# Feed-forward stage: squares and rotation one PSUM bank at a time, output projection one step later, token shift in two partition ranges

## The edit

- The squares (ACT) and the rotation products (DVE) are taken bank by bank, q and then k, and each bank has its own count of `f_qk_full`, `f_squared` and `f_turned`; the transposes of q and k wait for their own bank.
- `join_heads` works on `d`, four tiles behind, between `project_v` and the transposes of the probabilities, and writes MIXED instead of V_BANK. The addition to `y` follows it on DVE, now ahead of `sum_squares`.
- The shifted half of `f_h` comes in transfers of 112, 15 and 1 partitions, issued in the last step of the body instead of after its third; the unshifted half is copied by DVE instead of POOL, and the statistics stand behind the reciprocal.
- POOL adds the bias `b2` one step later, and ACT takes the first four exponentials of step 2 behind the copies of q and k.

The diff, with the line numbers of before; changed argument lists of `step` are left out.

```diff
@@ 600
-    f_qk_full, f_squared, f_turned = tile_sem("f_qk_full"), tile_sem("f_squared"), tile_sem("f_turned", 3)
+    f_qk_full, f_squared, f_turned = tile_sem("f_qk_full", 2), tile_sem("f_squared", 2), tile_sem("f_turned", 6)
@@ 614
-    f_h_left, f_shift_loaded = batch_sem("f_h_left"), starting("f_shift_loaded", 32)
+    f_h_left, f_shift_loaded = batch_sem("f_h_left"), starting("f_shift_loaded", 48)
@@ 623
+    SHIFT = 112
@@ 655
-                step(m, rows(0, m), rows(1, m), rows(2, m), rows(3, m), whole(-1), whole(-2), whole(1))
+                step(m, rows(0, m), rows(1, m), rows(2, m), rows(3, m), rows(4, m), whole(-1), whole(-2), whole(1))
@@ 695
+            if m == 3 and ln is not None:
+                half = slice(DIM // 2, DIM)
+                hold(sp, f_x_mid, upto(d.g))
+                hold(sp, f_hn_ready, upto_b(ln.g - 1, LT))
+                rows = y[:, bass.ts(ln.y, LT), half]
+                sp.dma_start(f_h[1:SHIFT + 1, :, half], rows[0:SHIFT, :, :]).then_inc(f_shift_loaded, 16)
+                sp.dma_start(f_h[SHIFT + 1:P, :, half], rows[SHIFT:P - 1, :, :]).then_inc(f_shift_loaded, 16)
+                sp.dma_start(f_h[0:1, 1:LT, half], rows[P - 1:P, 0:LT - 1, :]).then_inc(f_shift_loaded, 16)
@@ 701
-            if m == 2 and ln is not None:
-                half = slice(DIM // 2, DIM)
-                hold(sp, f_x_mid, upto(c.g))
-                hold(sp, f_hn_ready, upto_b(ln.g - 1, LT))
-                rows = y[:, bass.ts(ln.y, LT), half]
-                sp.dma_start(f_h[1:P, :, half], rows[0:P - 1, :, :]).then_inc(f_shift_loaded, 16)
-                sp.dma_start(f_h[0:1, 1:LT, half], rows[P - 1:P, 0:LT - 1, :]).then_inc(f_shift_loaded, 16)
@@ 744
-                hold(pool, f_shift_loaded, 32 * (mlp.g + 2))
+            if m == 1 and mlp is not None:
+                hold(pool, f_shift_loaded, 48 * (mlp.g + 2))
@@ 750
-            if m == 3 and ln is not None:
-                hold(pool, f_x_mid, upto(ln.g * LT + 3))
-                hold(pool, f_hn_ready, upto_b(ln.g - 1, LT))
-                nc.gpsimd.tensor_copy(f_h[:, :, 0:DIM // 2], y[:, bass.ts(ln.y, LT), 0:DIM // 2]).then_inc(f_h_left, 1)
@@ 755
-                pool.wait_ge(f_turned, upto(a.g, 3))
+                pool.wait_ge(f_turned, upto(a.g, 6))
@@ 781
-                pe.wait_ge(f_squared, upto(b.g))
-                pe.wait_ge(f_turned, upto(b.g, 3))
+                pe.wait_ge(f_squared, upto(b.g, 2))
+                pe.wait_ge(f_turned, upto(b.g, 6))
@@ 785
-            mm(ps[:, QK, :], h, f_wqkv[:, a.layer, 0:INNER], start=True, stop=True)
+            mm(ps[:, QK, :], h, f_wqkv[:, a.layer, 0:INNER], start=True, stop=True).then_inc(f_qk_full, 1)
@@ 789
-            pe.wait_ge(f_x_mid, upto(a.g - 4))
-            if a.first:
-                pe.wait_ge(f_v_moved, upto(a.g - 1))
+            pe.wait_ge(f_v_moved, upto(a.g - 1))
@@ 806
-        def mix_values(m, c, mlp):
+        def mix_values(c):
@@ 810
-            pe.wait_ge(f_oT_moved, upto(c.g - 1))
-            if m == 0 and mlp is not None:
-                pe.wait_ge(f_y_done, upto_b(mlp.g - 1))
-            if m == 1 and mlp is not None:
-                pe.wait_ge(f_hnT_moved, upto_b(mlp.g))
+            pe.wait_ge(f_x_mid, upto(c.g - 1))
@@ 827
-            if a is not None:
-                pe.wait_ge(f_squared, upto(a.g))
-                pe.wait_ge(f_turned, upto(a.g, 3))
-            else:
-                pe.wait_ge(f_qT_moved, upto(b.g - 1))
-                pe.wait_ge(f_kT_moved, upto(b.g - 1))
@@ 834
-            for k, full in enumerate((f_qT_full, f_kT_full)):
+            for k, (full, moved) in enumerate(((f_qT_full, f_qT_moved), (f_kT_full, f_kT_moved))):
+                if a is not None:
+                    pe.wait_ge(f_squared, upto(a.g - 1, 2) + k + 1)
+                    pe.wait_ge(f_turned, upto(a.g - 1, 6) + 3 * k + 3)
+                else:
+                    pe.wait_ge(moved, upto(b.g - 1))
@@ 840
-        def join_heads(a, c):
-            if a is not None:
-                pe.wait_ge(f_v_moved, upto(a.g))
-            else:
-                pe.wait_ge(f_x_mid, upto(c.g - 1))
-            pe.wait_ge(f_oT_moved, upto(c.g))
+        def join_heads(m, d, mlp):
+
+            if m == 0 and mlp is not None:
+                pe.wait_ge(f_y_done, upto_b(mlp.g - 1))
+            if m == 1 and mlp is not None:
+                pe.wait_ge(f_hnT_moved, upto_b(mlp.g))
+            if m == 2 and mlp is not None:
+                pe.wait_ge(f_gelued, upto_b(mlp.g, 3))
+            if m == 3 and mlp is not None:
+                pe.wait_ge(f_hid_ready, upto_b(mlp.g, 3))
+            pe.wait_ge(f_oT_moved, upto(d.g))
@@ 847
-                last = mm(ps[:, V_BANK, 0:DIM], f_oT[:, i * P:(i + 1) * P], f_wo[:, c.layer, i, :],
+                last = mm(ps[:, MIXED, 0:DIM], f_oT[:, i * P:(i + 1) * P], f_wo[:, d.layer, i, :],
@@ 851
-        def turn_normed(c, mlp):
-            if c is None:
-                pe.wait_ge(f_y_done, upto_b(mlp.g - 1))
+        def mixed_free(c, d):
+
+            if c is not None:
+                pe.wait_ge(f_oT_moved, upto(c.g))
+            elif d is not None:
+                pe.wait_ge(f_x_mid, upto(d.g))
+
+        def turn_normed(c, d, mlp):
+            mixed_free(c, d)
+            pe.wait_ge(f_y_done, upto_b(mlp.g - 1))
@@ 891
+            if d is not None:
+                join_heads(m, d, mlp)
@@ 897
-                mix_values(m, c, mlp)
+                mix_values(c)
@@ 909
-            if c is not None:
-                join_heads(a, c)
@@ 912
-                turn_normed(c, mlp)
+                turn_normed(c, d, mlp)
@@ 947
-                act.wait_ge(f_qk_full, upto(a.g))
@@ 949
-                nc.scalar.activation(f_sq[:, :], ps[:, QK:QK + 2, :].rearrange("p b n -> p (b n)"),
-                                     ACT.Square).then_inc(f_squared, 1)
+                for k in range(2):
+                    act.wait_ge(f_qk_full, upto(a.g - 1, 2) + k + 1)
+                    nc.scalar.activation(f_sq[:, k * INNER:(k + 1) * INNER], ps[:, QK + k, :],
+                                         ACT.Square).then_inc(f_squared, 1)
@@ 956
-            if s2 is not None:
+            if s2 is not None and m != 2:
@@ 968
+            if s2 is not None and m == 2:
+                exps(s2, 0)
@@ 997
-        qk = ps[:, QK:QK + 2, :].rearrange("p b (h d) -> p b h d", d=DF)
@@ 1011
-            dve.wait_ge(f_squared, upto(a.g))
-            tt(f_rc[:, :].rearrange("p (b h d) -> p b h d", b=2, d=DF), qk,
-               cs[:, 0, :, :].unsqueeze(2).broadcast_to([P, 2, HF, DF]), ALU.mult).then_inc(f_turned, 1)
-            out = f_rs[:, :].rearrange("p (b h d) -> p b h d", b=2, d=DF)
-            for h in range(2):
-                to, src = slice(h * 32, h * 32 + 32), slice((1 - h) * 32, (1 - h) * 32 + 32)
-                tt(out[:, :, :, to], qk[:, :, :, src],
-                   cs[:, 1, :, to].unsqueeze(2).broadcast_to([P, 2, HF, 32]), ALU.mult).then_inc(f_turned, 1)
+            for k in range(2):
+                heads = ps[:, QK + k, :].rearrange("p (h d) -> p h d", d=DF)
+                rc = f_rc[:, k * INNER:(k + 1) * INNER].rearrange("p (h d) -> p h d", d=DF)
+                rs = f_rs[:, k * INNER:(k + 1) * INNER].rearrange("p (h d) -> p h d", d=DF)
+                dve.wait_ge(f_squared, upto(a.g - 1, 2) + k + 1)
+                tt(rc, heads, cs[:, 0, k, :].unsqueeze(1).broadcast_to([P, HF, DF]), ALU.mult).then_inc(f_turned, 1)
+                for h in range(2):
+                    to, src = slice(h * 32, h * 32 + 32), slice((1 - h) * 32, (1 - h) * 32 + 32)
+                    tt(rs[:, :, to], heads[:, :, src],
+                       cs[:, 1, k, to].unsqueeze(1).broadcast_to([P, HF, 32]), ALU.mult).then_inc(f_turned, 1)
@@ 1028
+            hold(dve, f_x_mid, upto(ln.g * LT + 3))
+            nc.vector.tensor_copy(f_h[:, :, 0:DIM // 2], y[:, bass.ts(ln.y, LT), 0:DIM // 2]).then_inc(f_h_left, 1)
+            hold(dve, f_shift_loaded, 48 * (ln.g + 2))
@@ 1030
-            hold(dve, f_shift_loaded, 32 * (ln.g + 2))
@@ 1056
+            if d is not None:
+                dve.wait_ge(f_out_full, upto(d.g))
+                tt(y[:, d.t, :], y[:, d.t, :], ps[:, MIXED, 0:DIM], ALU.add).then_inc(f_x_mid, 1)
@@ 1061
-            if m == 3 and ln is not None:
-                statistics(ln)
@@ 1067
-            if c is not None:
-                dve.wait_ge(f_out_full, upto(c.g))
-                tt(y[:, c.t, :], y[:, c.t, :], ps[:, V_BANK, 0:DIM], ALU.add).then_inc(f_x_mid, 1)
+            if m == 3 and ln is not None:
+                statistics(ln)
```

More of the change, by code:

```diff
@@ L692, in sync_ffn, with step @@
         sp.wait_ge(f_zeros, F_ZEROS * (call + 1))
-        def step(m, a, b, s2, c, ln, mlp, nxt):
+        def step(m, a, b, s2, c, d, ln, mlp, nxt):
+            if m == 3 and ln is not None:
[6 more added lines that the diff above has]
```

(1 more changed line is left out.)

## The program it belongs to

```python
def shift_token(t):
    t1, t2 = jnp.split(t, 2, axis=-1)
    t2 = jnp.pad(t2, ((0, 0), (1, 0), (0, 0)))[:, :-1]
    return jnp.concatenate([t1, t2], axis=-1)

def _layer(x, wqkv, qs, ksc, wo, lg, lb, w1, b1, w2, b2):
    h = shift_token(x)
    q, k, v = jnp.split(h @ wqkv, 3, axis=-1)          # 8 heads of 64
    q, k = l2norm(to_heads(q)) * qs, l2norm(to_heads(k)) * ksc
    q, k = rotary_xpos(q, k)
    o = local_attention(q, k, to_heads(v))             # window 64, looks one window back
    x = x + o.transpose(0, 2, 1, 3).reshape(b, n, INNER) @ wo
    h = shift_token(x)
    mu, var = h.mean(-1, keepdims=True), h.var(-1, keepdims=True)
    h = (h - mu) / jnp.sqrt(var + 1e-05) * lg + lb
    a, g = jnp.split(h @ w1 + b1, 2, axis=-1)
    return x + (a * jax.nn.gelu(g, approximate=False)) @ w2 + b2
```

## Baseline

| what | value |
|---|---|
| time, median of 3 runs | 5037.47 us (5036.53 to 5040.27) |
| the profiled execution: its own time, its span | 5039.37 us, 5037.7 us |
| mean granted TensorE clock over the span | 0.864 |
| first feed-forward stage, 1260 to 2130 us: busy | PE 681.62, DVE 568.04, ACT 533.66, POOL 632.60 us |
| second feed-forward stage, 4140 to 5010 us: busy | PE 686.09, DVE 581.22, ACT 533.97, POOL 634.10 us |
| granted clock in these two stretches | 0.93, 0.93 |

### One profiled run, no edit

How to read it: one execution, slowest core, us unless ns; L and a number is a source line. 1 busy time by engine, 2 the same in 40 slices (tenths; PEclk the granted TensorE clock), 3 DMA queues, 4 the chain that set the end, 5 groups by cost and what they waited for, 6 DMA issues and landing times.

```text
span 5037.7 us, 101534 instructions
## 1 busy us (share of the span) xinstructions
PE 3958.2 (79%) x31924; PEld 2425.0 (48%) x31924; DVE 2871.0 (57%) x5889; ACT 2620.8 (52%) x6422; POOL 1703.7 (34%) x1415
## 2 busy tenths in 40 slices
PE   2999999996688888744666664999999917888886
PEld 1555555553455555522222222777777715555554
DVE  2555555555566676543444443666666656767664
ACT  1555555553566666423333332666666605666664
POOL 0000000000777777523222221111111128777773
PEclk9999999998899999865555555999999959999998
DMA  3222222221101101017999999777777611111111
GB/s 122 78 79 82 78 79 78 84 77 45 44 22 23 24 23 23 16 66 287 382 381 378 381 379 370 260 243 273 242 275 243 227 34 26 23 23 23 23 24 28
DMA packets 373723, 701.02 MB, mean 139 GB/s; under 512 B 53220, under 2 KB 160056, under 8 KB 373608
## 3 DMA queue, kind: packets, MB, share of 16 engines
q1 hardware_dynamic: 329576, 565.25, 32.8%
q0 software_dynamic: 44032, 134.30, 7.3%
HBM read 336.53 MB, written 314.64 MB: 129 GB/s over the span
## 4 chain that ended last, share of the span: by engine, by line
PE 60%; DMA 13%; DVE 7%; issue 7%; POOL 5%; ACT 3%; SPq 1%; DVEq 1%; POOLq 0%; ACTq 0%
DMA rel_k<-b_stage_k 12%; PE ps L332 5%; PE ps L1452 5%; PE ps L340 5%; PE ps L351 5%; PE ps L1461 5%; PE ps L862 4%; PE ps L1443 3%; PE ps L821 3%; PE ps L1472 3%; PE ps L882 2%; PE ps L836 2%; PE ps L847 2%; POOL f_rn L759 2%; PE ps L1344 2%
## 5 line engine op out<-in xcount | busy, mean ns | idle before, releaser
L1368 DVE COPY b_stage_k<-ps 128x640 f32<-128x640 f32 (+2 forms) x512 | 359.3, 722 | 471.1 <-DMA rel_k<-b_stage_k 412.3
L430 ACT ACTIVATE a_p<-a_s,a_min 128x512 f32<-128x512 f32 x512 | 367.1, 718 | 469.6 <-DVE a_min L474 469.6
L1365 ACT ACTIVATE b_stage_q<-ps 128x640 f32<-128x640 f32 (+2 forms) x512 | 316.4, 624 | 506.8 <-PE ps L1347 390.2
L474 DVE CUSTOM_DVE_ANT_0 a_s<-ps,a_table 128x512 f32<-128x512 f32 x512 | 333.5, 689 | 374.4 <-PE ps L332 371.8
L1526 ACT ACTIVATE c_p<-c_s,c_min 128x512 f32<-128x512 f32 x512 | 371.0, 725 | 291.9 <-PE ps L1461 179.8
L1344 PE MATMUL ps<-b_e,b_st_k 48*128 48x512 bf16 (+1 forms) x512 | 305.9, 597 | 263.8 <-DVE b_stage_k L1368 263.8
L1561 DVE CUSTOM_DVE_ANT_0 c_s<-ps,c_rq 128x512 f32<-128x512 f32 x512 | 353.2, 690 | 202.5 <-PE ps L1452 189.8
L188 POOL COPY y<-ln_rows 128x512 f32 x32 | 19.9, 621 | 1305.2 <-DVE ln_rows L180 1305.2
L757 POOL TENSOR_TENSOR f_rot<-f_rc,f_rs 128x1024 f32<-128x1024 f32 x128 | 302.9, 2367 | 354.3 <-DVE f_rs L1017 354.0
L942 ACT ACTIVATE f_p<-f_s,f_min 128x128 f32<-128x128 f32 x1024 | 397.6, 392 | 39.6 <-DVE f_min L1005 35.6
L759 POOL TENSOR_TENSOR f_rn<-f_ss,f_power 128x16 f32<-128x16 f32 x128 | 373.8, 2920 | 14.3 <-DVE f_ss L1026 0.4
(11 more groups left out here) (171 smaller groups left out, 9374.7 us busy)
## 6 DMA issues: line engine op xcount, KB each, us to landing
rel_q<-b_stage_q SPq DMA_DIRECT2D x64, 1280.0 KB, 7.7
rel_k<-b_stage_k SPq DMA_DIRECT2D x64, 1280.0 KB, 7.7
c_rq<-rel_q SPq DMA_DIRECT2D x64, 1024.0 KB, 7.3
c_rk<-rel_k POOLq DMA_DIRECT2D x64, 1024.0 KB, 11.8
a_table<-skew_bias SPq DMA_DIRECT2D x64, 896.0 KB, 4.6
f_vb<-f_v SPq DMA_DIRECT2D x256, 128.0 KB, 2.3
rel_k<-b_stage_k SPq DMA_DIRECT2D x32, 1024.0 KB, 9.4
rel_q<-b_stage_q SPq DMA_DIRECT2D x32, 1024.0 KB, 5.3
```

Source lines behind the costliest of these rows:

```text
L430: nc.scalar.activation(a_p[:, lt % 2, h, :], a_s[:, lt % 2, h, :], ACT.Exp, bias=a_min[:, lt % 2, h:h + 1], scale=-1.0, accum_out=a_sum[:, ...
L1368: moves_b1(dve, 1, lambda out, src: nc.vector.tensor_copy(out, src))
```

## Measured

The kernel now needs 2.4% less time.

The changed kernel takes 4913.91 us (median of 4 runs, 4911.87 to 4922.49) against 5037.0 us for the kernel before on the same chip: 123 us less, ratio 0.9756, 95% interval 0.9727 to 0.9785.

A forecast was written before the change was run, and what follows sets the result against it. The prediction took a ring of waits between DVE, PE, ACT and POOL as the bound; 4.2 plus 1 less 0.8 us gave 4.4 us a batch, 140 us over 32 batches: 5037 − 140 = 4897 us, range 4820 to 4985 us.

The forecast's parts named there:

- its 4.2 us a batch: DVE's wait for the output projection before adding to y: the projection a step later takes 4.2 us a batch out.
- The prediction's net: Both feed-forward stages: gains less costs, 4.4 us a batch, 140 us over 32 batches.
- the predicted 1 us for the bank-wise order: DVE starts under the second projection, q transposes run under DVE's second half: an estimated 1 us a batch more gained.
- wait for ACT's exponentials at the reciprocal: DVE's wait for ACT's last exponentials, 14.7 us in two batches, was to stay in the loop.
- the copy on DVE and the smaller instructions: Cost on DVE of copying the unshifted half and of smaller instructions: an estimated 0.8 us a batch.
- POOL's chain of four instructions a tile: On POOL: said to keep PE from gaining all of its 7.75 us a batch.
- The danger named by the prediction: Later shift, if 112 partitions are as slow as 127, holds DVE's statistics about 6 us a batch: 5088 us; slower, 0.09.

## Looking back

### Why the prediction was right, and which of its sizes were off

**The main cause.** The change gains 123 us (5037.0 to 4913.91 us) mainly because the output projection is made a step later. With the projection and its addition put back at the end of the step, in the bank of v, and everything else left as changed, the kernel took 5004.07 us, 90 us more than the changed 4913.91 us. DVE's loop sets the pace of a batch: mask, rotation, copy of the probabilities, then PE's mixing, ACT's copy and exponentials, DVE's reciprocal, and the next mask. Before, the addition of the projection stood between the reciprocal and the next mask, and DVE waited 3.7 us a batch for PE there (43.6 us in the 11.72 batches of 1400 to 2000 us). Now the product has long been made when DVE adds it, and the idle time ahead of this addition is 0.0 us in the trace. The prediction said that this wait would go, and it did; its 4.2 us a batch came from two batches of which one was a long one. Not all of the 90 us is this wait: with the projection put back, DVE waits 1.8 us a batch for it, of 3.47 us that a batch lost. With the same edit came 0.6 us of wait for the MLP product, a copy to `f_h` that took 0.8 us longer, 1.0 us more of wait for the exponentials (114.4 us in 11.85 batches against 110.2 us in 12.72) and a granted clock of 0.94 instead of 1.00; no run parts these. The later bias on POOL, the order of the exponentials on ACT and the move of the copy to DVE were never taken out alone; what each gives or costs is not shown.

**What DVE got and what it gave back.** The prediction's net was 4.4 us a batch; measured were 4.04 and 4.21 us in the two stages. That it came so near is in part luck, for waits that the prediction did not count nearly cancel. Over 1400 to 2000 us DVE's idle time fell from 16.0 to 10.8 us a batch ((600 − 412.48) / 11.72 and (600 − 462.28) / 12.72). The waits that went were 3.7 us for the projection (predicted: 4.2), 0.8 us for the squares (13.1 us in the stretch before, 4.0 after; a part of the predicted 1 us for the bank-wise order), and, not in the prediction's sum, 2.2 us for the last MLP product (25.9 and 0.6) and 1.5 us for the shift (20.2 and 3.4). Of these, 2.1 us came back as a longer wait for ACT's exponentials at the reciprocal (76.4 us before, 110.2 after), the next link of the same loop, which the prediction had as staying as it was, and 1.0 us as idle time at the mask and at the copy of the probabilities (0 and 1.3 us before, 7.0 and 7.3 after).

**The costs were sized somewhat too low.** The prediction set the copy on DVE and the smaller instructions at 0.8 us a batch. Measured, the rotation in instructions of half the old size takes 1.4 us a batch more (22.8 against 20.0 us in two batches) and the copy 0.3 us. Part of this is hidden, as instructions that follow each other overlap at their ends (one product runs from 1701.52 to 1702.20 us, the next begins at 1702.12): in all, DVE's busy time grew from 35.2 to 36.3 us a batch (412.48 / 11.72 and 462.28 / 12.72).

**What keeps PE from the rest.** The prediction named POOL's chain of four instructions a tile. The trace does not show that: PE's idle time ahead of the transposes fell from 15.5 to 7.5 us in two batches, all of these 7.5 us end with DVE's rotation, and POOL itself still waits 20.7 us for the same products. PE's wait for POOL's probabilities is small beside that (3.3 us, where it was 2.5).

**The bank-wise order was worth more than said, and partly for another reason.** The prediction gave it 1 us a batch, 32 us. With squares and rotation over both banks again the kernel took 4967.47 us, 54 us more than changed. A good third of this goes with PE's clock, which the prediction did not mention: with whole banks PE stands idle 2.77 us ahead of the transposes in one step, the granted clock falls from 1.00 to 0.50, and eight transposes take 1.94 us instead of 1.06. When that idle time was filled with repeated products of v, the clock stayed at 1.00 and the time fell to 4939.73 us, 28 us less; some 8 of these 28 us are two DVE instructions that took less time. The other 26 us go with the earlier squares and transposes, less what DVE's shorter rotation gives back. The runs do not part these; what the traces show is DVE's wait for the squares in step 2, 0.39 us with the banks one at a time and 1.34 us with both.

**The clock alone is not the cause.** The granted clock in the first stage (1400 to 2000 us) rose from 0.95 to 1.00 with the change. But the kernel before, with PE's idle time filled in three steps of four, reached 0.97 and gained only 18 us (5016.97 us); at this price the whole rise to 1.00 would be some 45 us, an estimate. The projection's 90 us and the bank-wise order's 54 us make more than 123 us, since each was taken away with the other present. One thing that both cost is the clock: in that stretch it is at 1.00 only with both, 0.94 without the later projection and 0.95 without the bank-wise order.

**The danger named by the prediction was real, and the split avoids it.** It was that the shift, issued some 7 us later in the body, would hold up the statistics if 112 partitions were as slow as 127. With one transfer of 127 at the new place the kernel took 5109.53 us, slower than before; the prediction's price for this case was 5088 us, 21 us too low. The transfers of 112, 15 and 1 have all landed 4.4 us after the first issue, the one of 127 after 10.4 us. While the 127 partitions were on their way, in the kernel before, the DMA engines were busy 0.08 of the time (1714 to 1720 us), that is about 1.3 of the core's 16:

```profile
1714.00:1720.00 6.00, 3.20 (x33) 2.30 (x33) 5.97 (x7) 4.38 (x13) 1.45 (x1) 1.00 0.08 16
```

By the Trainium skill, DMA: Bandwidth & Descriptors, section "Why a DMA increments its semaphore by 16 and not by 1", the number of DMA engines is the largest up to 16 that divides the slowest dimension of both sides; that makes 1 engine for 127, 16 for 112, 15 for 15. The trace agrees as far as it goes: the transfer time of about 1.3 engines for 127, near 1 and far from 16, and less than half the time to land for 112 and 15. The next issue on the same queue takes longer too: 6.92 us behind the 127 partitions (1712.77 us in the kernel before), 0.98 us behind the 112.

The split is a condition of the gain and gives little by itself: alone, in the kernel before, it brought the time to 5020.17 us, 15 us less; in the first stage the period did not change (51.19 us), as DVE waited just as long further on.

### What to carry to other kernels

Look for the loop of waits that closes over a step, and move out of it the work whose consumer can be a step late; then follow where the saved time stands next, here at the exponentials. When an issue is moved later, price its transfer first: a DMA of 127 partitions that was nearly hidden (1.4 us of wait) cost 196 us at the new place. An idle stretch on PE can cost twice, once as idle time and once as a lower clock behind it: it did so after 1.95 and 2.77 us here, though not after another of 2.80 us, so look at the granted clock behind each.

### What the runs showed of the hardware that was not expected

A tiny DVE instruction seems to be held by POOL. In the kernel after, `f_lv` reads and writes 4 elements a partition, begins while POOL multiplies `f_qk` (1696.70 to 1698.60 us) and ends with it (1697.88 + 0.74 = 1698.62 us):

```profile
1696.70 1.90 POOL L762 TENSOR_TENSOR f_qk<-f_rot,f_rn 128x1024 f32<-128x1024 f32 x1
...
1697.88 0.74 DVE L1051 TENSOR_SCALAR f_lv<-f_mv 128x4 f32<-128x4 f32 x1
```

Where it ran beside POOL's `f_rn`, in a batch of the kernel before, it took 0.17 us. The copy to `f_h` behaves alike: in the changed kernel with squares and rotation over both banks again, one began under the same POOL instruction (1712.59 to 1714.49 us) at 1713.17 us and took 1.47 us; the mean there is 1277 ns, in the changed kernel 294 ns (1400 to 2000 us). By the Trainium skill, SBUF — State Buffer, section "Who interferes with whom", DVE in some modes and POOL take a shared port for a whole instruction, and the second one waits. The rows agree in the time at which `f_lv` ends; no run here moved the two apart to test it.
